# A DLRM tower on one core: eleven small-table lookups of the first block done by matrix products, and the weight joins moved into the second block

### What does this kernel compute?

```python
def _cin_layer(x_prev, x0, W, b):
    return jnp.einsum('bik,bjk,hij->bhk', x_prev, x0, W) + b[None, :, None]
...
x1 = _cin_layer(inputs, inputs, W1, b1)          # H1 = 128
x2 = _cin_layer(x1, inputs, W2, b2)              # H2 = 128
return jnp.sum(jnp.concatenate([x1, x2], axis=1), axis=-1)
...
e = jnp.stack([tbl_0[ids[:, 0]], ..., tbl_25[ids[:, 25]]], axis=1)
h = jnp.concatenate([z, dense_ctx], axis=1)
h = jnp.maximum(h @ W_top1 + b_top1, 0.0)
h = jnp.maximum(h @ W_top2 + b_top2, 0.0)
y = h @ W_top3
```

### Which lines change?

The fields are reordered on the host so that seven tables of 1000 rows and four of 1250 come first. For block 0 these eleven are no longer gathered: GpSimd issues 15 gathers there, 93 in all. Their whole tables (0.9 MB and 0.66 MB) come in by two DMAs, into room of `w12` that is free then. An index is parted into its low eight bits (`place`) and the rest (`option`). TensorE broadcasts the places over the partitions (`cast`), VectorE compares them with the row number to make one-hot columns (`heat`), TensorE multiplies these with the tables (`pick`), 22 products between those of `F`, and VectorE selects among the 4 or 5 options by a masked product and a sum (`choose`). The fields of block 0 are turned, multiplied and spread in another order. All joins of the weights now stand among the first twelve fields of block 1, and the multiplications of block 1's first chunk after them; block 0's packing moves from ScalarE to VectorE. W1 and all of W2 are loaded on SyncE's queue.

```diff
+FOLDS = 2
+SPAN = FOLDS * P
+KINDS = [(7, 4), (4, 5)]
+N_PICK = sum(n for n, _ in KINDS)
+OPTIONS = max(options for _, options in KINDS)
+PER_BANK = [4, 2]
...
-    CUTS = [0, HALF, 20, 24]
-    NCUT = len(CUTS) - 1
-    DIRECT = range(CUTS[-1], NF)
+    DIRECT = range(24, NF)
+    PARTS = [[(N_PICK, 18), (0, 7), (18, 22), (7, N_PICK), (22, 24)]] + [[(0, HALF), (HALF, 20), (20, 24)]] * (BLOCKS - 1)
     LAG = 6
+
+    def spread_by(b):
+        return sum(len(parts) for parts in PARTS[0:b])
+
+
+    ORDER = [[*range(N_PICK, 18), *range(0, 7), *range(18, 22), *range(7, N_PICK), *range(22, NF)]]
+    ORDER += [list(range(NF))] * (BLOCKS - 1)
+
+    def turned_by(b, f0, f1):
+        return NF * b + 1 + max(ORDER[b].index(f) for f in range(f0, f1))
+
+
+    PICKED = []
+    for kind, (n, options) in enumerate(KINDS):
+        at = sum(m for m, _ in KINDS[0:kind])
+        PICKED += [(kind, at + i, min(PER_BANK[kind], n - i)) for i in range(0, n, PER_BANK[kind])]
+    CASTS = [range(n, min(n + 4, N_PICK)) for n in range(0, N_PICK, 4)]
+
+    def gathers(b, f):
+        return len([n for n in range(b % 2, b + 1, 2) if n > 0 or f >= N_PICK])
...
+        picked_ps = [z2_ps, z1_ps, *h1_ps]
...
             sp.wait_ge(s_ids0, 16)
-            for n in range(0, len(W2_CHUNKS), 2):
+            sp.dma_start(w1_nat[:, :, :], w1_in).then_inc(s_w1, 16)
+            load_w2(sp, 0)
+            sp.dma_start(small[0][:, :, :, :].rearrange("p f h r -> p (f h r)"), small_in[0]).then_inc(s_small[0], 16)
+            load_w2(sp, 1)
+            load_w2(sp, 2)
+            sp.dma_start(small[1][:, :, :, :].rearrange("p f h r -> p (f h r)"), small_in[1]).then_inc(s_small[1], 16)
+            for n in range(3, len(W2_CHUNKS)):
...
-                for f in range(NF):
+                for f in range(N_PICK if b == 0 else 0, NF):
...
-            act.wait_ge(s_ids0, 16)
-            act.dma_start(w1_nat[:, :, :], w1_in).then_inc(s_w1, 16)
-            for n in range(1, len(W2_CHUNKS), 2):
-                load_w2(act, n)
...
+                if c == 11:
+                    spread(0, 0)
+                if c == 15:
+                    spread(0, 1)
+                if c == 20:
+                    spread(0, 2)
+            spread(0, 3)
+            spread(0, 4)
...
-                    pack(act, nc.scalar.copy, 0, 0)
...
-                    pack(act, nc.scalar.copy, 0, 1)
...
+            def name_rows():
+
+                ids0 = idx[:, 0, 0:N_PICK]
+                nc.vector.tensor_scalar(place[:, :], ids0, SPAN - 1, None, ALU.bitwise_and).then_inc(s_place, 1)
+                nc.vector.tensor_scalar(option[:, :], ids0, SPAN.bit_length() - 1, None,
+                                        ALU.arith_shift_right).then_inc(s_option, 1)
+                dve.wait_ge(s_place, 1)
+                nc.vector.tensor_copy(place_f[:, :], place[:, :]).then_inc(s_place_f, 1)
+                dve.wait_ge(s_row_of, 1)
+                nc.vector.tensor_copy(row_of_f[:, :], row_of[:, :]).then_inc(s_row_of_f, 1)
+                dve.wait_ge(s_option, 1)
+                for o in range(OPTIONS):
+                    last = nc.vector.tensor_scalar(mask[:, :, o], option[:, :], float(o), None, ALU.is_equal)
+                last.then_inc(s_mask, 1)
+
+            def heat(n):
+
+                dve.wait_ge(s_row_of_f, 1)
+                dve.wait_ge(s_cast, n + 1)
+                fields = CASTS[n]
+                at = picked_ps[n][:, 0:len(fields) * P].rearrange("p (f n) -> p f n", n=P)
+                for h in range(FOLDS):
+                    last = nc.vector.tensor_scalar(hot[:, fields[0]:fields[-1] + 1, h, :], at, row_of_f[:, h:h + 1],
+                                                   None, ALU.is_equal)
+                last.then_inc(s_hot, 1)
+
+            def choose(n):
+
+                kind, f, m = PICKED[n]
+                options = KINDS[kind][1]
+                i = f - PICKED[[k for k, _, _ in PICKED].index(kind)][1]
+                dve.wait_ge(s_mask, 1)
+                dve.wait_ge(s_picked, n + 1)
+                rows = picked_ps[n][:, 0:m * options * K].rearrange("p (f o k) -> p f o k", o=options, k=K)
+                nc.vector.tensor_tensor(kept[kind][:, i:i + m, :, :], rows, mask[:, f:f + m, 0:options].unsqueeze(3)
+                                        .to_broadcast([P, m, options, K]), ALU.mult).then_inc(s_kept, 1)
+                dve.wait_ge(s_kept, n + 1)
+                nc.vector.tensor_reduce(emb[0][:, f:f + m, :], kept[kind][:, i:i + m, :, :].rearrange(
+                    "p f o k -> p f k o"), mybir.AxisListType.X, ALU.add).then_inc(s_chosen, 1)
+
             def turn(b, f):
-                dve.wait_ge(s_emb[b % 2][f], 16 * (b // 2 + 1))
+                if b == 0 and f < N_PICK:
+                    dve.wait_ge(s_chosen, 1 + [f in range(f0, f0 + m) for _, f0, m in PICKED].index(True))
+                else:
+                    dve.wait_ge(s_emb[b % 2][f], 16 * gathers(b, f))
                 nc.vector.transpose(embT[b % 2][:, :, f], emb[b % 2][:, f, :]).then_inc(s_turned, 1)
...
+            def join(f):
+                if f == 0:
+                    dve.wait_ge(s_F, NF)
+                    own_two(0, 0, 6)
+                elif f == 1:
+                    own_two(0, 6, HALF).then_inc(s_fold, 1)
+                elif f == 2:
+                    dve.wait_ge(s_fold, 1)
+                    own_third(0, 1, HALF).then_inc(s_fold, 1)
+                elif f == 3:
+                    dve.wait_ge(s_fold, 2)
+                    place_own(0).then_inc(s_fold, 1)
+                    cross_two(0, 0, 6)
+                elif f == 4:
+                    cross_two(0, 6, HALF)
+                    cross_one(0).then_inc(s_fold, 1)
+                elif f == 5:
+                    dve.wait_ge(s_fold, 4)
+                    cross_third(0, 1, HALF).then_inc(s_w12t, 1)
...
+            dve.wait_ge(s_ids0, 16)
+            name_rows()
+            heat(0)
             dve.wait_ge(s_w1, 16)
             nc.vector.tensor_tensor(w1f[:, :], w1_nat[:, 0, :], w1_nat[:, 1, :], ALU.add).then_inc(s_w1f, 1)
-
-            for f in range(NF):
+            heat(1)
+            heat(2)
+            for f in range(N_PICK, 18):
                 turn(0, f)
-                if f == 4:
-                    dve.wait_ge(s_wz, 16)
-                    nc.vector.tensor_tensor(wz[:, :, :].rearrange("p s h -> p (s h)"), wz_nat[:, 0, :],
-                                            wz_nat[:, 1, :], ALU.add).then_inc(s_wzf, 1)
-                if f > 0:
-                    multiply(0, f - 1)
-                if f == HALF:
-                    add_alone(0)
-                join_block0(f)
-            multiply(0, NF - 1)
+                if f >= HALF:
+                    multiply(0, f)
+            choose(0)
+            choose(1)
+            for f in range(0, 7):
+                turn(0, f)
+            for f in range(0, 7):
+                multiply(0, f)
+            for f in range(18, 22):
+                turn(0, f)
+                multiply(0, f)
+            choose(2)
+            choose(3)
+            for f in range(7, N_PICK):
+                turn(0, f)
+            for f in range(22, NF):
+                turn(0, f)
+            for f in range(7, HALF):
+                multiply(0, f)
+            add_alone(0)
+            for f in range(22, NF):
+                multiply(0, f)
+            dve.wait_ge(s_wz, 16)
+            nc.vector.tensor_tensor(wz[:, :, :].rearrange("p s h -> p (s h)"), wz_nat[:, 0, :],
+                                    wz_nat[:, 1, :], ALU.add).then_inc(s_wzf, 1)
 
             for b in range(1, BLOCKS):
                 if b >= 2:
-                    dve.wait_ge(s_diag_act, NCUT * (b - 1))
+                    dve.wait_ge(s_diag_act, spread_by(b - 1))
                 for f in range(NF):
                     turn(b, f)
                     if b == 1:
-                        join_block1(f)
-                    if f == LAG:
-                        dve.wait_ge(s_T_ps, NG * (b - 1) + GROUPS)
-                    if LAG <= f < HALF:
-                        multiply(b, 2 * (f - LAG))
-                        if 2 * (f - LAG) + 1 < HALF:
-                            breathe()
-                            multiply(b, 2 * (f - LAG) + 1)
-                    if b >= 2 and f == 8:
-                        pack(dve, nc.vector.tensor_copy, b - 1, 0)
-                    if b >= 2 and f == HALF:
-                        pack(dve, nc.vector.tensor_copy, b - 1, 1)
+                        join(f)
+                        if f == HALF - 1:
+                            pack(dve, nc.vector.tensor_copy, 0, 0)
+                            for j in range(HALF):
+                                multiply(b, j)
+                                if j % 2:
+                                    breathe()
+                            pack(dve, nc.vector.tensor_copy, 0, 1)
+                    else:
+                        if f == LAG:
```

(162 more changed lines are left out.)

### Where does the old version spend its time?

How to read it: one execution, slowest core, us unless ns; L and a number is a source line. 1 busy time by engine, 2 the same in 40 slices (tenths; PEclk the granted TensorE clock), 3 DMA queues, 4 the chain that set the end, 5 groups by cost and what they waited for, 6 DMA issues and landing times.

```text
span 170.3 us, 3041 instructions
## 1 busy us (share of the span) xinstructions
PE 136.1 (80%) x1068; PEld 124.1 (73%) x1068; DVE 98.2 (58%) x515; ACT 102.3 (60%) x200; POOL 104.8 (62%) x110
## 2 busy tenths in 40 slices
PE   0299980004998979999999997699979399999995
PEld 0156640004987969998999996699979299999993
DVE  5125799899799615471199935625996463216100
ACT  0977778521479899848668566376381656662022
POOL 4778787777777777777777777777777740000000
PEclk9999998555699985899999999999999759999999
DMA  2996100001110110001111110100010100000000
GB/s 16 361 369 204 18 12 12 12 15 15 18 12 12 15 16 14 14 13 15 15 12 15 13 14 12 15 15 14 15 15 12 14 12 4 0 0 4 0 0 0
DMA packets 5115, 5.80 MB, mean 34 GB/s; under 512 B 2118, under 2 KB 3914, under 8 KB 4972
## 3 DMA queue, kind: packets, MB, share of 16 engines
q0 software_dynamic: 3328, 1.71, 7.3%
q1 hardware_dynamic: 1196, 2.75, 5.0%
q10 hardware_dynamic: 576, 1.15, 1.8%
HBM read 5.60 MB, written 0.00 MB: 33 GB/s over the span
## 4 chain that ended last, share of the span: by engine, by line
POOL 56%; PE 19%; issue 18%; DMA 2%; ACT 2%; POOLq 1%; DVE 0%
POOL emb L236 56%; PE ring L577 7%; PE z_ps L594 4%; PE z_ps L644 3%; PE h_ps L635 3%; DMA emb<-in_tbl,idx 1%; ACT diag L260 1%; DMA idx<-in_ids 1%; POOLq L83 1%; PE h_ps L626 1%; PE z_ps L652 1%; PE z_ps L611 0%; ACT h L296 0%; ACT z L285 0%; ACT y L303 0%
## 5 line engine op out<-in xcount | busy, mean ns | idle before, releaser
L236 POOL DMA_INDIRECT emb<-in_tbl,idx x104 | 104.1, 1001 | 32.8 <-issue 31.4
L577 PE MATMUL ring<-diag,pairs 128*96 128x108 f32 (+1 forms) x512 | 52.6, 266 | 19.3 <-DVE diag L369 15.6
L577 PEld LDWEIGHTS ring<-diag,pairs 128*96 128x96 f32 (+1 forms) x512 | 51.2, 176 | 21.0 <-issue 19.5
L360 DVE STREAM_TRANSPOSE embT<-emb 128x32 f32<-128x32 f32 x104 | 24.6, 238 | 39.8 <-DMA emb<-in_tbl,idx 39.5
L277 ACT COPY room_t<-ring 96x432 f32<-96x432 f32 (+1 forms) x64 | 32.6, 518 | 22.2 <-PE ring L577 22.2
L260 ACT COPY diag<-embT 32x416 f32<-32x416 f32 (+2 forms) x48 | 31.5, 657 | 14.0 <-DVE embT L360 13.5
L377 DVE TENSOR_TENSOR pairs<-embT 128x32 f32<-128x32 f32 (+12 forms) x104 | 37.0, 372 | 2.9 <-PE ring L577 2.6
L594 PE MATMUL z_ps<-room_t,w 124*128 124x128 f32 (+7 forms) x256 | 33.7, 294 | 0.1
L594 PEld LDWEIGHTS z_ps<-room_t,w 124*128 124x128 f32 (+7 forms) x256 | 32.4, 208 | 0.8 <-DVE room_t L203 0.3
L567 PE MATMUL ring<-w1f,room_t 128*128 128x352 f32 x52 | 17.6, 503 | 7.5 <-DVE w1f L517 7.5
L567 PEld LDWEIGHTS ring<-w1f,room_t 128*128 128x128 f32 x52 | 10.9, 211 | 13.7 <-DVE w1f L517 7.5
(11 more groups left out here) (53 smaller groups left out, 87.1 us busy)
## 6 DMA issues: line engine op xcount, KB each, us to landing
emb<-in_tbl,idx POOLq DMA_INDIRECT x104, 2.4
top<-in_top SPq DMA_DIRECT2D x1, 1026.5 KB, 12.2
room_t<-in_w SPq DMA_DIRECT2D x3, 256.0 KB, 5.0
room_t<-in_w ACTq DMA_DIRECT2D x3, 256.0 KB, 6.3
wz_nat<-in_wz SPq DMA_DIRECT2D x1, 640.0 KB, 7.9
w_nat<-in_w ACTq DMA_DIRECT2D x1, 352.0 KB, 4.3
room_t<-in_w SPq DMA_DIRECT2D x1, 128.0 KB
out_y<-y SPq DMA_DIRECT2D x4, 0.5 KB
```

The costliest lines, as they stand in the source:

```text
L236: nc.gpsimd.indirect_dma_start(emb[b % 2][:, f, :], None, tables[f], bass.IndirectOffsetOnAxis(ap=idx[:, b, f:f + 1], axis=0)).then_inc(s_ ...
L360: nc.vector.transpose(embT[b % 2][:, :, f], emb[b % 2][:, f, :]).then_inc(s_turned, 1)
L577: last = nc.tensor.matmul(ring[n % RING][0:ROWS_OF[c], i * WIDE:(i + 1) * WIDE], pairs[c][:, r, :], diag[:, r, :, :], start=True, stop=True)
```

### How long did it take before?

| | |
|---|---|
| time, median of 3 runs | 172.15 us (172.14 to 172.57) |
| profiled execution | 172.11 us, its span 170.3 us |
| mean granted TensorE clock | 0.91 |
| busy: TensorE, VectorE, ScalarE, GpSimd | 136.1, 98.2, 102.3, 104.8 us |
| chain that ended last | GpSimd (the gathers) 56%, issue 18%, TensorE 19% |
| last gather leaves GpSimd / its rows have landed | 129.3 / 132.1 us |

### Did it help?

New time over old: 0.9307, so faster.

The changed kernel takes 160.21 us (median of 4 runs, 159.62 to 160.27) against 172.28 us of the kernel before (4 runs, 172.14 to 172.57): ratio 0.9307, 95% interval 0.9273 to 0.934, so 12.1 us less. Some runs of a kernel are slower than its others; the medians in this document are of all runs and the ratios of the fast ones alone, so the two don't divide out exactly. The profiled execution took 160.23 us with a span of 158.3 us, against 170.3 us before. TensorE is busy 140.4 us (before 136.1), VectorE 110.5 (98.2), ScalarE 96.3 (102.3), GpSimd 93.8 (104.8); the mean granted clock is 0.967 (0.91).

A forecast was written before the change was run, and what follows sets the result against it. Gathers bound the kernel; with eleven fewer, TensorE would, from block 1's sums at 76 to 77 us at 28 us a block: span end 160 to 161, 9 us less, plus 1 us for unseen waits; 163.0 us, range 158.5 to 168.5.

The forecast's parts named there:

- the stream of gathers: GpSimd's 104 gathers, about 1.25 us each, end last; eleven fewer end the stream 13.5 us earlier, more than TensorE can yield.
- Block 0: First block on TensorE: its sums were expected at 35 us instead of 40.65, with hardly any idle time.
- the first chunk's joins ready at 46: VectorE's joins start at about 35 us; first half ready at 46, TensorE idle some 5 us, second half at 57 to 58.
- VectorE's compares and choices: Extra VectorE work in block 0, some 8 us, against joins of about 10 us a chunk taken out there.
- a higher clock with the idle time gone: TensorE at block 0's sums: hardly any idle time and so a higher granted clock; no size given.
- 28 us for each block: TensorE's time per block from block 1's sums at 76 to 77 us, giving block 3 at 132 us.
- the 1 us added for unseen waits: Allowance of 1 us for waits not seen, added to the forecast end of the span at 160 to 161 us.
- the last gather's rows landing at 132 us: End of the gathers in the kernel before, with block 3's TensorE work behind it, 27 us from 141.2 us.
- the extra products: 33 TensorE products of about 0.3 us in block 0, 10 us, held by its idle time from 25 to 40.65 us.
- The prediction's strongest objection: First stage slips: 1.6 MB more loads and ScalarE's spreads hold F until 45 us; 173 us or more; slower given 0.07.

### Why was the prediction right, and where its sizes were off?

**The main cause.** The prediction said that the stream of gathers set the end, that eleven fewer would end it 13.5 us earlier, and that TensorE, which can't yield so much, would then set it. That holds. The last gather leaves GpSimd at 123.8 us instead of 138.3, and the changed kernel takes 160.2 us against 172.3. With eleven unread gathers added behind block 0's fifteen, and nothing else touched, it took 171.6 us (ratio to the kernel before 1.002, 0.997 to 1.007): the whole gain hangs on the length of the stream. These gathers also delay block 1's sums by 4.4 us, but block 3's then come another 6.9 us late, with TensorE waiting. With five it took 163.8 us. And the kernel before with nothing but block 0's eleven gathers left out, their rows zeroed, took 160.2 us.

**What bounds it now.** Wherever gathers set the pace, block 3's sums start 2.7 to 2.9 us after the last one has left GpSimd: 141.24 after 138.3 in the kernel before, 133.97 after 131.2 with five added, 140.65 after 137.9 with eleven. In the changed kernel it is 5.4 us (129.21 after 123.8), and 6.7 us in a profile of it on another chip (129.17 after 122.5). The difference, 2.6 to 3.9 us or two to three gathers, is what the stream has to spare. That taking away still more gathers would gain nothing follows from this, but no run shows it. From 75.85 us to block 3's sums TensorE is busy 26.4 us of every 26.7 at a granted clock of 1.00. When block 1 starts is set by VectorE: its joins are ready at 56.4 us, TensorE has waited 2.8 us for them, and from there TensorE works with hardly a gap up to 75.85.

**Block 0.** The prediction put its sums at 35 us (35.30), `F`'s end near 31 (the last product of `F` ended at 31.4), the first chunk's joins ready at 46 with TensorE idle for some 5 us (44.95, idle 1.9 us, as the sums took 7.8 us and not the some 6 that this implies, at a granted clock of 0.79 from 35 to 43 us), the second's at 57 to 58 (56.4), block 1's sums at 76 to 77 (75.85). VectorE's compares and choices were put at some 8 us and took 9.4. It expected a higher clock with the idle time gone; that came in part only: the kernel before was granted 0.72 from 41 to 49 us, the first 8 us of its sums.

**The term that was mis-sized.** Block 3's sums were put at 132 us and the end of the span at 160 to 161; they came at 129.21 and 158.3. The prediction took 28 us for each block. From one block's sums to the next it is 26.7 us: 75.85, 102.53, 129.21. The kernel before had the number. Its block 1 lasted from 78.61 to 107.80, 29.2 us, of which 2.6 us were a wait ahead of block 2's sums; without it 26.6 us are left. The 27 to 28 us lie between that and the stretches as they stand, the 29.2 us with the wait and the 29.1 us from the last block's sums to the end of the span, which hold the top's last layer twice, for block 2 and for block 3, and the store of the result. Two blocks at 1.3 us too much make 2.6 us; the last one was put 1.1 us too short, which gives part of that back, and block 1 started 0.65 us ahead of the middle of its 76 to 77. So the span ended 2.2 us before the middle of 160 to 161, and the 1 us added for unseen waits wasn't needed either. Together this covers the difference between 163.0 forecast and 160.2 measured. The errors had either sign, and that they cancelled in part is luck.

**A row misread.** The prediction has the last gather's rows landing at 132 us. That was the gather of block 3's field 19. The last one left at 138.3 us. The prediction thus had 9 us between the last landing and block 3's sums at 141.2 that it didn't explain; six more gathers lie in them. The chain of waits leaves the gathers at field 19 because ScalarE's second spread of block 3 waits for it, and in ScalarE's order the copy that block 2's top layers need (`keep_z2`) stands behind that spread. The two ways meet: the second layer's products of block 2, which `keep_z2` held up, end as block 3's sums start at 141.24, and the transposes of the last gathers' rows end at 140.84. A chain shows the last step that mattered, not the last of its kind. The forecast saving of 13.5 us in the stream was unhurt, as both ends moved; it was 14.5 us.

**Where the 12 us lie.** 2.8 us up to block 1, 9.3 us between block 1 and block 3. The second part is 6.4 us of waits (2.59 ahead of block 2's sums, 0.97 and 2.88 in its weighing and its first layer), and the rest slower products: from 131 to 141 us the kernel before was granted 0.66 of the clock, 0.50 of it (1.2 GHz) from 136 us on, behind the wait of 2.88 us, and the changed kernel 1.00 at the same place of its work (119 to 129 us). The 32 records of the top's first two layers took 0.61, 2.93 and 3.48 us in the kernel before, and 2.23 and 1.95 us in the changed one, so 2.8 us more. The wait was thus paid twice. Not every wait was: behind the one of 2.59 us the granted clock was 1.00 from 107.8 to 131 us. The Trainium skill, TensorE: Matmul & The Clock Gate, Part 1, says of the clock that "the default state is throttled, and activity releases the throttle"; the trace agrees, with 0.59 granted from 26 to 40 us, in which TensorE did nothing, and 0.66 from 131 to 141 us, in which it waited and then worked.

**The picks.** The prediction said that TensorE's idle time from 25 to 40.65 us would hold the extra products, and put them at 10 us. TensorE's 33 products took 10.5 us in all. The 4.9 us of the casts ran ahead of `F`, mostly in time in which TensorE had waited for W1, and the 5.6 us of the picks among `F`'s products, whose end moved from 25.1 to 31.4 us, into that idle time. Zeroed rows in place of the eleven lookups, with neither gathers nor picks and the joins in their old place, gave 160.2 us against 161.0 for the changed kernel on the same chip, ranges that overlap, and in both traces block 3's sums start at 129.2 us. So the substitute costs nothing that can be seen on the path, though the times alone leave up to a microsecond open.

**The moved joins.** They gain nothing alone: in the kernel before they made it 173.6 us, ratio 1.007 (1.002 to 1.013), with block 1's sums at 82.1 us instead of 78.6 and block 3's still at 141.4. They serve the picks: VectorE's work is the same in sum, but block 0's sums can start before the joins. Neither half does this alone: these sums started at 40.65 us in the kernel before, at 40.05 with only the joins moved, at 39.60 with only the eleven gathers left out, and at 35.30 in the changed kernel. With the first chunk's joins put back ahead of block 0's last products, these sums started at 41.9 us instead of 35.3, everything from block 1 on came 1.9 us later, and the kernel took 162.0 us.

**The other side.** The prediction's strongest objection was that loading the tables and ScalarE's spreads would hold `F` up until 45 us, for 173 us in all. `F` ended at 31.4. The 1.6 MB of tables were in time, as all loads together moved about 390 GB/s between 4 and 15 us, and ScalarE's spreads held `F` up by 1.6 us in all.

### What carries over to other kernels?

Where one queue of fixed-cost items sets the end, a lookup in a small table can be given to engines that are idle at that stage, here at no price that shows, but the worth of each item taken away ends where the next engine's steady period begins; read that period from an undisturbed block, with its waits taken off. Look also at the clock behind each wait: one of 2.9 us was followed by products at half the clock, one of 2.6 us wasn't. When extra work goes into a stage, move what that stage's end doesn't need behind it: it is worth nothing while the queue is the limit, and something once the queue isn't.

### What did the runs show of the hardware?

The first matrix products run at the lower clock, though the view of the profile prints a granted clock of 1.00 for their stretch. Changed kernel, its first products from 4 us on and those of the same size from 12 us on (ns of a record: least, median, most; first and last start):

```profile
L672 PE MATMUL z_ps<-ident,place_f x16: 421/421/551, 4.0 to 7.3; 128*128 128x128 f32 x16
```

```profile
L683 PE MATMUL z_ps<-w,hot x28: 273/275/275, 12.0 to 15.0; 128*128 128x128 f32 x28
```

And records of that size in the kernel before from 136 to 141 us, where 0.50 was granted (busy us, mean ns of a record):

```profile
L635 PE MATMUL h_ps<-z,top 128*128 128x128 f32 x11 | 2.6, 421 | 0.0
```

The first ones take as long as those at 0.50. The trace's own list of clock stretches begins only at 8.1 us in the changed kernel, where the records of the casts fall from 421 to 274 ns, and at 11.4 us in the kernel before, so the 1.00 printed for earlier times isn't a measurement. In the kernel before the slow start fell on `F`, whose first four records took 794 ns at the median against 459 for all 52. In the changed kernel the casts, done while `F`'s weights were still under way, took it over, and `F`'s products fell from 17.6 to 16.4 us in all.

The end of a gather on GpSimd is not its landing: in the kernel before the gather of block 3's field 19 is on GpSimd from 129.65 to 130.60 us, while its rows have landed at 132.06, 2.41 us after its start, and the turn that waits for them starts at 132.08. The Trainium skill, Perfetto Trace Analysis, DMA Instruction — SWDGE (GPSIMD), says that the profiled end is when the descriptors are written and not when the data have moved; the trace agrees.

Delaying a stream also hits work that stands behind it by program order only: with eleven unread gathers ahead of block 1's, its first turn came at 39.33 us after 4.92 us of idle time on VectorE, and the joins of weights, which need no gathered row, ended 5 us later.
